# Attention heads on one core: queries projected two heads ahead, the row of reciprocals by transposes, the shift with one tensor operand, weights loaded from SyncE's queue

**Trace summary.** How to read it: one execution, slowest core, us unless ns; L and a number is a source line. 1 busy time by engine, 2 the same in 40 slices (tenths; PEclk the granted TensorE clock), 3 DMA queues, 4 the chain that set the end, 5 groups by cost and what they waited for, 6 DMA issues and landing times. The chain is left out here.

```text
span 1850.2 us, 23339 instructions
## 1 busy us (share of the span) xinstructions
PE 1650.0 (89%) x7316; PEld 753.7 (41%) x7316; DVE 1618.4 (87%) x2088; ACT 1416.3 (77%) x1979; POOL 969.6 (52%) x1355
## 2 busy tenths in 40 slices
PE   7988988998989889889989898898898988988799
PEld 6733333333333333333333333333333333333344
DVE  6679999999989999999989999999989999999565
ACT  5578888888878888888878888888878888888422
POOL 3246556565555565565555655555546555555320
PEclk9999999999999999999999999999999999999999
DMA  6599999999999999999999999999999999999611
GB/s 211 179 188 191 187 190 186 188 190 183 190 173 185 186 190 188 190 183 191 183 176 190 186 188 190 183 190 183 188 175 189 188 189 185 190 187 182 150 44 48
DMA packets 1092405, 330.84 MB, mean 179 GB/s; under 512 B 1070336, under 2 KB 1076768, under 8 KB 1092288
## 3 DMA queue, kind: packets, MB, share of 16 engines
q1 hardware_dynamic: 1080128, 296.22, 87.1%
q0 software_dynamic: 12160, 33.18, 6.6%
HBM read 50.39 MB, written 10.49 MB: 33 GB/s over the span
## 5 line engine op out<-in xcount | busy, mean ns | idle before, releaser
L969 DVE TENSOR_REDUCE mx<-S 128x1 f32<-128x1024 f32 x512 | 621.1, 1213 | 123.9 <-PE S L830 123.9
L925 ACT ACTIVATE S<-S,shift,unscale 128x1024 f32<-128x1024 f32 x512 | 602.0, 1176 | 158.0 <-DVE shift L975 145.9
L961 DVE TENSOR_TENSOR halves<-S,halves 128x1024 f16<-128x1024 f32 x512 | 621.6, 1214 | 2.6 <-ACT halves L934 2.6
L934 ACT ACTIVATE halves<-S 128x1024 f16<-128x1024 f32 x512 | 523.8, 1023 | 16.1
L828 PE MATMUL S<-kvTH,qeH 128*128 128x512 f16 x1024 | 392.2, 383 | 97.6 <-POOL qeL L740 93.2
L753 POOL TENSOR_TENSOR diagonal<-ident,recip 128x512 f32<-128x512 f32 x128 | 131.7, 1029 | 493.0 <-PE O L862 480.1
L830 PE MATMUL S<-kvTH,qeL 128*128 128x512 f16 x1024 | 388.1, 379 | 0.0
L829 PE MATMUL S<-kvTL,qeH 128*128 128x512 f16 x1024 | 388.1, 379 | 0.0
L840 PE MATMUL O<-PT,kvn 128*128 128x512 f16 x1024 | 243.6, 381 | 0.0
L975 DVE SCALAR_TENSOR_TENSOR shift<-mx,unscale,c_lift 128x1 f32<-128x1 f32 x512 | 225.8, 441 | 18.2
L828 PEld LDWEIGHTS S<-kvTH,qeH 128*128 128x128 f16 x1024 | 99.4, 97 | 332.1 <-POOL qeL L740 146.9
(11 more groups left out here) (263 smaller groups left out, 2018.6 us busy)
## 6 DMA issues: line engine op xcount, KB each, us to landing
weff<-weff_scratch POOLq DMA_DIRECT2D x126, 192.0 KB, 4.6
wv<-in_wv POOLq DMA_DIRECT2D x128, 64.0 KB, 3.1
PT<-halves SPq DMA_TRANSPOSE x512, 5.0
raw<-in_raw SPq DMA_DIRECT2D x8, 772.0 KB, 6.7
weff_scratch<-w_split SPq DMA_DIRECT2D x8, 768.0 KB, 5.2
x<-in_x SPq DMA_DIRECT2D x4, 1024.0 KB, 6.8
x_all<-in_x SPq DMA_DIRECT2D x3, 1024.0 KB, 5.6
out<-y SPq DMA_DIRECT2D x3, 1024.0 KB, 4.3
```

What stands on the lines that cost most here:

```text
L925: nc.scalar.activation(S[:, t % SLOTS, :], S[:, t % SLOTS, :], ACT.Exp, bias=shift[:, col:col + 1], scale=keep["unscale"][:, 0:1], accum_o ...
L934: nc.scalar.activation(halves[u][:, 0, :], S[:, t % SLOTS, :], ACT.Copy).then_inc(high_out, 1)
L961: v.tensor_tensor(halves[u][:, 1, :], S[:, t % SLOTS, :], halves[u][:, 0, :], ALU.subtract).then_inc(low_out, 1)
L969: v.reduce_max(mx[:, col:col + 1], S[:, t % SLOTS, :], AX.X).then_inc(max_ready, 1)
```

**Timings so far.**

| What | Value |
|---|---|
| median of 3 runs | 1857.53 us (1855.07 to 1859.63) |
| the profiled execution | 1852.05 us, span 1850.2 us, granted clock 0.994 |
| busy, share of the span | PE 89%, DVE 87%, ACT 77%, POOL 52% |
| maximum (L969, DVE) x512 | 1213 ns |
| exponential (L925, ACT) x512 | 1176 ns |
| low half (L961, DVE) x512 | 1214 ns |
| high half (L934, ACT) x512 | 1023 ns |
| shift (L975, DVE) x512 | 441 ns |
| copy of the values' sum, osum (L940, ACT) x128 | 597 ns |
| maximum to the next maximum with no idle time between (from 903.96 us) | 2.51 us |
| exponential to its tile's high half, start to start (from 915.00 us) | 1.33 us |
| high half to the copy of the queries, start to start (from 916.33 us) | 0.92 us |
| copy of the queries to the next exponential, start to start (from 917.25 us) | 0.87 us |
| first values matmul to the next scores, start to start (from 908.63 us) | 2.80 us |

**Task.**

```python
q_c = hidden_size @ Wq_c.T + bq_c                       # (2, 1024, 192)
q = (q_c @ Wq_up.T + bq_up).reshape(b, s, NH, Q_HEAD)   # 32 heads of 128 + 64
kv = hidden_size @ Wkv_c.T + bkv_c                      # 64 latent + 64 rope
kvu = (kv_nope @ Wkv_up.T + bkv_up)                     # keys 128, values 128 a head
scores = jnp.einsum('bhqd,bhkd->bhqk', q, k) / np.sqrt(Q_HEAD)
attn = jax.nn.softmax(scores, axis=-1)
o = jnp.einsum('bhqk,bhkv->bhqv', attn, v)
out = jnp.einsum('bhsv,Hv->bsH', o, Wo) + bo            # summed over the heads
```

**Modification.** The queries of head g+2 are projected, copied and split in step g, with three buffers of qeH and qeL. The row of reciprocals comes from four TensorE transposes of a broadcast column, at the end of TensorE's step, in place of a diagonal that GpSimd built and a matmul with ones; ScalarE copies that row to SBUF ahead of the fourth exponential, and VectorE multiplies it with the values' sum, which it now reads from the bank O. VectorE negates the maximum in the reduction and makes the shift with a tensor_scalar, and it normalizes in the first tile's turn rather than in the second's. The two loads of a head's weights, which GpSimd's queue issued, are issued by SyncE's, one ahead of the four transposing transfers and one between the second and the third.

```diff
--- before.py
+++ after.py
...
@@ -679,12 +681,25 @@
                 sp.dma_start(PT[par][:, :, u * P:(u + 1) * P], halves[u][:].rearrange("p t s -> p (t s)"),
                              transpose=True).then_inc(turned[u], 16)
 
+            def load_weights(k):
+                sp.wait_ge(q_filled, k - 1)
+                sp.dma_start(f32(weff[k % 2][:].rearrange("p t c -> p (t c)")),
+                             dram["weff_h"][k % NH]).then_inc(weff_next[k % 2], 16)
+
+            load_weights(2)
+
             def body(g, b, h, par):
-                if exists(g):
-                    if g >= 2:
-                        sp.wait_ge(pv_done, g - 1)
-                    for u in range(UN):
-                        turn(g, u, par)
+                if g >= 2:
+                    sp.wait_ge(wv_split, g - 1)
+                sp.dma_start(wv[par][:], dram["wv"][h]).then_inc(wv_in[par], 16)
+                if g >= 2:
+                    sp.wait_ge(pv_done, g - 1)
+                turn(g, 0, par)
+                turn(g, 1, par)
+                if exists(g + 3):
+                    load_weights(g + 3)
+                turn(g, 2, par)
+                turn(g, 3, par)
 
             steps(sp, body, after=0)
 
...
@@ -733,34 +747,16 @@
             ahead = {20 + t: partial(biased, t) for t in range(UN)} | {28: rows, 36: signed_rows}
             ahead |= {40 + 2 * (KT * j + k): partial(weights, j, k) for j in range(3) for k in range(KT)}
 
-            def split_q(nxt, i):
-                pool.wait_ge(q_copied, nxt + 1)
-                nc.gpsimd.tensor_copy(qeH[i][:], qef[i][:]).then_inc(q_high, 1)
-                pool.wait_ge(q_high, nxt + 1)
-                nc.gpsimd.tensor_tensor(qeL[i][:], qef[i][:], qeH[i][:], ALU.subtract).then_inc(q_low, 1)
-
-            split_q(0, 0)
-
-            def load_weights(g, weights, par):
-                pool.wait_ge(q_filled, g - 1)
-                pool.dma_start(f32(weff[par][:].rearrange("p t c -> p (t c)")), weights).then_inc(weff_next[par], 16)
-
-            def spread(g, i):
-
-                pool.wait_ge(recip_ready, g + 1)
-                if g:
-                    pool.wait_ge(row_filled, g)
-                nc.gpsimd.tensor_tensor(diagonal[:], ident[:].unsqueeze(1).broadcast_to((P, UN, P)),
-                                        recip[:, i * UN:(i + 1) * UN].unsqueeze(2).broadcast_to((P, UN, P)),
-                                        ALU.mult).then_inc(diagonal_ready, 1)
+            def split_q(k):
+                pool.wait_ge(q_copied, k + 1)
+                nc.gpsimd.tensor_copy(qeH[k % 3][:], qef[k % 2][:]).then_inc(q_high, 1)
+                pool.wait_ge(q_high, k + 1)
+                nc.gpsimd.tensor_tensor(qeL[k % 3][:], qef[k % 2][:], qeH[k % 3][:], ALU.subtract).then_inc(q_low, 1)
+
+            split_q(0)
+            split_q(1)
 
             def body(g, b, h, par):
-                if exists(g):
-                    if g >= 2:
-                        pool.wait_ge(wv_split, g - 1)
-                    pool.dma_start(wv[par][:], dram["wv"][h]).then_inc(wv_in[par], 16)
-                if exists(g - 1):
-                    spread(g - 1, 1 - par)
                 if exists(g - 2) and exists(g - 1):
                     pool.wait_ge(onorm_ready, g - 1)
                     if g >= 3:
...
@@ -768,10 +764,6 @@
                     nc.gpsimd.tensor_copy(onormH[:], onorm[:]).then_inc(onorm_high, 1)
                     pool.wait_ge(onorm_high, g - 1)
                     nc.gpsimd.tensor_tensor(onormL[:], onorm[0:KVL, :], f32(onormH[0:KVL, :]), ALU.subtract).then_inc(onorm_low, 1)
-                if exists(g) and exists(g + 1):
-                    split_q(g + 1, 1 - par)
-                if exists(g + 2):
-                    load_weights(g + 2, dram["weff_h"][(h + 2) % NH], par)
                 if exists(g - 1):
                     i = 1 - par
                     if g >= 3:
...
@@ -781,6 +773,8 @@
                     nc.gpsimd.tensor_tensor(wvs[:], wv[i][0:KVL, :], unit[0:KVL, :], ALU.mult).then_inc(copied, 1)
                     pool.wait_ge(copied, 2 * g)
                     nc.gpsimd.tensor_tensor(wvL[i][:], wvs[:], f32(wvH[i][0:KVL, :]), ALU.subtract).then_inc(wv_split, 1)
+                if exists(g + 2):
+                    split_q(g + 2)
                 if g in ahead:
                     pool.wait_ge(ffn_in, 16 * 9)
                     ahead[g]()
...
@@ -791,8 +785,8 @@
         def _(pe):
             mm = nc.tensor.matmul
 
-            def project_queries(nxt, b, i):
-
+            def project_queries(nxt):
+                b, i = nxt // NH, nxt % 2
                 if nxt < 2:
                     pe.wait_ge(weff_in[i], 16)
                 else:
...
@@ -806,10 +800,12 @@
                 mm(O[:], w[:, 2, :], keep["qbH"][:, tok], start=False, stop=False)
                 mm(O[:], w[:, 2, :], keep["qbL"][:, tok], start=False, stop=True).then_inc(q_filled, 1)
 
-            project_queries(0, 0, 0)
+            project_queries(0)
 
             for _ in range(8):
                 mm(S[:, SLOTS - 1, 0:BLK], keep["kvTH"][:, 0:P], keep["kvTH"][:, 0:BLK], start=True, stop=True)
+            pe.wait_ge(q_copied, 1)
+            project_queries(1)
 
             def body(g, b, h, par):
                 on = exists(g)
...
@@ -825,15 +821,16 @@
                     for c in range(2):
                         keys = slice((b // 2) * SEQ + c * BLK, (b // 2) * SEQ + (c + 1) * BLK)
                         out = S[:, t % SLOTS, c * BLK:(c + 1) * BLK]
-                        mm(out, qeH[par][:, q], keep["kvTH"][:, keys], start=True, stop=False)
-                        mm(out, qeH[par][:, q], keep["kvTL"][:, keys], start=False, stop=False)
-                        last = mm(out, qeL[par][:, q], keep["kvTH"][:, keys], start=False, stop=True)
+                        mm(out, qeH[g % 3][:, q], keep["kvTH"][:, keys], start=True, stop=False)
+                        mm(out, qeH[g % 3][:, q], keep["kvTL"][:, keys], start=False, stop=False)
+                        last = mm(out, qeL[g % 3][:, q], keep["kvTH"][:, keys], start=False, stop=True)
                     last.then_inc(scores_ready, 1)
 
                 def values():
 
-                    if on:
-                        pe.wait_ge(q_copied, g + 1)
+                    if g >= 3:
+                        pe.wait_ge(onorm_ready, g - 2)
+                    pe.wait_ge(row_out, g - 1)
                     for u in range(UN):
                         pe.wait_ge(turned[u], 16 * (g - 1))
                     for kt in range(KEYT):
...
@@ -856,38 +853,33 @@
                     mm(projection[t], keep["vsum"][:, t * P:(t + 1) * P], keep["wo"][:], start=True,
                        stop=True).then_inc(projected0, 1)
 
-                def repeat_row(out):
-
-                    pe.wait_ge(diagonal_ready, g - 1)
-                    mm(out, square[:], diagonal[:].rearrange("p u c -> p (u c)"), start=True, stop=True).then_inc(row_filled, 1)
-
-                def next_queries():
-                    if g >= 2:
-                        pe.wait_ge(onorm_ready, g - 1)
-                    project_queries(g + 1, (g + 1) // NH, 1 - par)
+                def repeat_row(k, out):
+
+                    pe.wait_ge(recip_ready, k + 1)
+                    for u in range(UN):
+                        at = k % 2 * UN + u
+                        last = nc.tensor.transpose(out[:, u * P:(u + 1) * P], recip[:, at:at + 1].broadcast_to((P, P)), ident[:])
+                    last.then_inc(row_filled, 1)
 
                 if on:
                     scores(0)
                 if g == NG:
                     pe.wait_ge(low_out, UN * NG - 1)
                     project_tile(UN - 1)
-                if g == NG + 1:
-
-                    repeat_row(S[:, 2, 0:BLK])
                 if exists(g - 2):
                     values()
                 if g == NG:
-                    pe.wait_ge(ones_set, 3)
-                    repeat_row(S[:, 2, BLK:2 * BLK])
+
+                    repeat_row(g - 1, S[:, 2, :])
                 if on:
                     scores(1)
-                    if g >= 2:
-                        pe.wait_ge(ones_set, 3)
-                        pe.wait_ge(o_out, g - 1)
-                        repeat_row(O[:])
                     scores(2)
-                    if exists(g + 1):
-                        next_queries()
+                    if exists(g + 2):
+                        if g >= 2:
+                            pe.wait_ge(onorm_ready, g - 1)
+                        else:
+                            pe.wait_ge(q_copied, g + 2)
+                        project_queries(g + 2)
                     if h == 2 and b:
                         pe.wait_ge(vsum_out, b)
                         pe.wait_ge(ffn_in, 16 * 9)
...
@@ -902,12 +894,20 @@
                         mm(V[:], bv[:], ones[:], start=True, stop=False)
                 if exists(g - 2) and exists(g - 1):
                     output()
```

(82 more changed lines are left out.)

**Estimate beforehand.** The prediction took a ring of waits through the queries to bound a head, falling from 12.67 to about 11.85 us; 128 times 0.82 is 105 us, a few more at the ends: 1857.5 - 108 = 1749 us, range 1700 to 1788.

**Effect.** The edit saved 5.8% of the run time.

The changed kernel takes 1750.77 us (median of 4 runs, 1746.13 to 1754.44) against 1858.38 us for the kernel before: a ratio of 0.942, with an interval of 0.9396 to 0.9448. The forecast was 1749 us.

A forecast was written before the change was run, and what follows sets the result against it.

The forecast's parts named there:

- Projecting two heads ahead cuts this ring: Ring through the queries, 12.67 us a head: projecting earlier takes 4.4 us of projection, copy and split out of it.
- The 0.77 us shift should come down to 0.22: VectorE's shift after the second tile's maximum: with GpSimd's diagonal gone, it falls from 0.77 us to the 0.22 others took.
- The ring that is left takes 11.85 us: Path from second maximum through ScalarE's copies of queries and row, values and second scores: 11.85 us a head after the change.
- The DMA engines bound a head near 10.3 us: DMA engines show about 2.4 us of a head with next to no bytes moved, so they bound it near 10.3 us.
- The way that was named to the slow side: Weights delay the turns in their queue; transposing transfers limit a head at 12.9 us, about 1885 us; chance of slower 0.05.

**Why the prediction was right in its time, and where its account was not.**

- **The main cause.** Before the change a head was set by a ring through its queries: the second tile's maximum, its shift, the normalization, the projection, ScalarE's copy, GpSimd's two splits, the next head's first scores, its values, its second scores. TensorE waited 93.2 us for qeL and 71.1 us for onorm, and VectorE 123.9 us for scores. The change shortens this ring at two places. The shift alone, put into the kernel before, gives 65 us (1795.69 against 1860.71), and the look-ahead alone 78 us (1777.42 against 1855.34). Together and with nothing else they give 128 us (1728.38 against 1856.07), more than the 108 us of the whole change (1750.77 against 1858.38).

- **"Projecting two heads ahead cuts this ring"** was right: the wait for qeL, the low part of the queries, goes with it. But the look-ahead had too large a part in the account. With the look-ahead alone undone the kernel keeps 72 of the 108 us (1783.78 us). The short shift by itself, in the kernel before, gives 65 us, so that it can account for most of those 72; what the earlier normalization and the rest add was not measured by itself.

- **"The 0.77 us shift should come down to 0.22"** was near in size (0.27 us), and for the second maximum it is worth more than a side remark: 0.5 us a head, 64 us over 128 heads, 65 measured. The prediction put the shorter shift down to the diagonal's going. The run with the new form beside the old diagonal shows that the form suffices: started in the middle of a 1.03 us diagonal, the tensor_scalar took 0.27 us, while the scalar_tensor_tensor had ended with the diagonal. The Trainium skill, page "SBUF — State Buffer", section "Who interferes with whom", states that a VectorE instruction with two SBUF inputs contends with a GpSimd instruction that reads SBUF, and that one with at most one SBUF input, outside the 2-port modes, does not. The trace agrees with that rule, 0.77 us against 0.27 us.

- **"The ring that is left takes 11.85 us"** was near the ring, but the time of 1750.77 us against 1749 forecast owes something to luck. The path is there, as counted: maximum, shift, second tile's exponential and high half, copy of the queries, third tile's exponential and high half, copy of the row, values, second scores. It takes 11.73 us, the length of 84 of the 127 heads of the trace from one normalization to the next, 0.12 less than the sum. The other heads are mostly longer, 27 of them by 0.25 us or more, which the prediction put at nothing; they bring the mean to 11.92 us. From 12.73 that is a fall of 0.81 us a head, as forecast (0.82), since the two errors nearly cancel.

- **The step that failed** is that this ring was given as the one limit. With the row's copy one instruction earlier the kernel took 1759.87 us, 9 us more and not less, as VectorE's low half then waited 115.6 us for the high half (25.2 before) and the projection 74.9 us for the weights weff (42.8 before). With the copy of the queries cut from 773 to 353 ns it took 1754.28 us, as the projection then waited 110.1 us for weff. Only with that copy cut and the weights' loads back in GpSimd's queue did the most frequent length of a head fall to 11.39 us, in 56 of 127, and the time to 1729.49 us (1719.42 to 1741.14). So besides the ring that was counted, the path from ScalarE's high half straight to VectorE's low half and the weights' load behind the turns stand close to it: the most frequent lengths of a head in these runs lie between 11.39 and 11.79 us.

- **"The DMA engines bound a head near 10.3 us"** was not put to the test: in no kernel here is the most frequent length of a head under 11.39 us. The bytes alone leave out the order in the queue, though. In the changed kernel SyncE's queue shows hardly a gap, 11.5 us from one load of weff to the next, but 405.6 of its 1400 us between 150 and 1550 us were waits for low halves, so that it was not full. With the loads back in GpSimd's queue the kernel took 1741.72 us, and with the copy of the queries cut short as well ScalarE waited 84.2 us for the turns. The way that was named to the slow side, the weights in the queue of the turns, does exist, in small: about 9 us (1741.72 against 1750.77, with ratios whose intervals overlap a little), not enough to outweigh the gain.

- **What stays open.** The whole change is 22 us behind look-ahead and shift alone. About 9 us of that go to the loads in SyncE's queue; for the other 13 us the row by transposes, ScalarE's later copy of it and the earlier normalization were not taken apart. The most frequent length of a head is 11.73 us with the loads in either queue and 11.59 us with look-ahead and shift alone. That 0.14 us is 18 us over 127 heads by estimate, so that a longer path in the undisturbed heads seems to make most of the distance. What lengthens the 27 long heads was not separated, nor whether the turns' own rate is the last limit or their place in the order.

**What to carry to other kernels.**

Follow the ring of waits once around a loop and list every instruction on it with its own duration: a tiny one may be worth as much as a restructuring, as the 128x1 shift was (65 us) beside the look-ahead (78 us). Compare equal instructions of one group in the timeline; 0.22 us and 0.77 us for the same form point to another engine's work beside it. Once a ring is cut, count all paths that end near its new length, the queue of transfers too, and look at how the lengths of the single heads are spread, for a mean can hide a shorter ring under a few long heads. A change that relieves one path alone may give nothing (1754.28 us against 1750.77) or lose (1759.87 us). And try the parts of a change alone: here two of them without the rest were faster than the whole.

**What was not expected of the hardware.**

- The new form of the shift is not slowed at all beside GpSimd's 1.03 us tensor_tensor (0.27 us, and 272 to 276 ns in all 512 of them with the diagonal still there), though unhindered it is a little longer than the old one (0.22 us).
- The issue of a transposing transfer of 512 KB took at least 1.3 us of SyncE's queue in every kernel. The median is 2.1 us before the change and 2.3 us after it, but waits for the low halves are in it, 405.6 us between 150 and 1550 us after the change, or by estimate 3.4 us a head of 11.8 us.
